# One-hots of fetched tiles made by comparisons on VectorE in place of squares and relu on ScalarE

**Profile.** One profiled execution on the slowest core, in us unless ns is written; L12 is line 12 of the kernel. 1 busy time (PEld: TensorE's weight loads), 2 busy tenths in 40 slices (PEclk: granted clock), 3 DMA queues, 4 the chain that ended last, 5 costly groups with the idle time before them and its releaser, 6 DMA issues.

```text
span 1719.0 us, 26839 instructions
## 1 busy us (share of the span) xinstructions
PE 1327.2 (77%) x7381; PEld 1206.4 (70%) x7381; DVE 1049.1 (61%) x2851; ACT 908.6 (53%) x1515; POOL 1265.1 (74%) x1330
## 2 busy tenths in 40 slices
PE   2005577769889988998889888888889988998857
PEld 1005577769778877887778777787778877887747
DVE  6997567756555556555555555555556555555547
ACT  4995333346555555555555555555555555555514
POOL 7677777777777777777777777777777777777770
PEclk9999967769998999999999999999999999899978
DMA  6112344432223222222322222222222222322251
GB/s 120 24 25 65 112 125 129 126 89 65 66 66 79 65 65 66 65 65 64 80 71 66 65 65 65 65 70 75 66 65 65 65 65 66 83 67 65 58 116 40
DMA packets 86857, 125.65 MB, mean 73 GB/s; under 512 B 28796, under 2 KB 38763, under 8 KB 85463
## 3 DMA queue, kind: packets, MB, share of 16 engines
q0 software_dynamic: 41984, 45.50, 15.9%
q1 hardware_dynamic: 43109, 78.08, 14.4%
q10 hardware_dynamic: 1650, 1.04, 0.3%
HBM read 121.09 MB, written 3.42 MB: 72 GB/s over the span
## 4 chain that ended last, share of the span: by engine, by line
POOL 67%; issue 23%; DVE 6%; PE 2%; DMA 1%; POOLq 0%; SPq 0%; DVEq 0%
POOL ring L572 65%; DVE early L881 4%; POOL early_x L538 2%; DMA ring<-node_table,e_src 1%; PE psum L1354 1%; PE psum L1355 1%; DMA sums<-in_dst 0%; PE psum L1272 0%; POOLq L569 0%; SPq L370 0%; DVE sums L1076 0%; DVE e_dst L794 0%; POOLq L570 0%; DVE least L770 0%; DVE most L771 0%
## 5 line engine op out<-in xcount | busy, mean ns | idle before, releaser
L572 POOL DMA_INDIRECT ring<-node_table,e_src x1184 | 1134.1, 958 | 360.9 <-issue 360.6
L1293 PE MATMUL psum<-table_hi,node_hot 128*128 128x462 f32 x1792 | 691.1, 386 | 0.0
L1293 PE MATMUL psum<-table_lo,node_hot 128*128 128x462 f32 x1792 | 676.8, 378 | 0.0
L1272 PE MATMUL psum<-ring 128*128 128x120 f32 x2368 | 347.2, 308 | 203.3 <-DVE ring L1087 193.1
L1272 PEld LDWEIGHTS psum<-ring 128*128 128x128 f32 x2368 | 321.1, 218 | 234.8 <-DVE ring L1087 221.6
L696 ACT ACTIVATE node_hot<-early,minus_ids 128x256 fp32r<-128x256 f16 x896 | 370.0, 493 | 14.3 <-DMA early<-key_rows 8.5
L1293 PEld LDWEIGHTS psum<-table_hi,node_hot 128*128 128x128 f32 x1792 | 347.3, 194 | 38.7
L1293 PEld LDWEIGHTS psum<-table_lo,node_hot 128*128 128x128 f32 x1792 | 345.4, 193 | 39.1
L961 DVE TENSOR_TENSOR psum<-e_w,ring 128x8 f32<-128x8 f32 x148 | 27.8, 188 | 489.4 <-DMA ring<-node_table,e_src 489.4
L662 ACT ACTIVATE ring<-attr 128x512 f32<-128x512 f32 x148 | 93.2, 630 | 425.8 <-DVE attr L964 425.8
L699 ACT ACTIVATE node_hot<-node_hot,ones 128x1792 fp32r<-128x1792 f32 x128 | 229.5, 1793 | 4.2
(11 more groups left out here) (160 smaller groups left out, 753.0 us busy)
## 6 DMA issues: line engine op xcount, KB each, us to landing
attr<-in_edge_attr SPq DMA_DIRECT2D x73, 512.0 KB
ring<-node_table,e_src POOLq DMA_INDIRECT x1184, 2.5
src_all<-in_src SPq DMA_DIRECT2D x8, 1024.0 KB
early<-key_rows SPq DMA_DIRECT2D x32, 256.0 KB, 3.9
early<-in_edge_attr SPq DMA_DIRECT2D x64, 128.0 KB
early<-in_edge_attr SPq DMA_DIRECT2D x16, 256.0 KB, 2.7
early_x<-degree_rows SPq DMA_DIRECT2D x2, 1568.0 KB, 14.6
early_x<-in_x,early_idx POOLq DMA_INDIRECT x128
```

What stands on the lines that cost most here:

```text
L572: nc.gpsimd.indirect_dma_start(out=feat[:, u, j, D:BLOCK], out_offset=None, in_=table, in_offset=bass.IndirectOffsetOnAxis(ap=e_src[:, c + ...
L1272: last = nc.tensor.matmul(to[:, 0:3 * WINDOW], features[:, j, 0:2 * D], hots[:, j].rearrange("p k n -> p (k n)"), start=(j == 0), stop=(j ...
L1293: last = nc.tensor.matmul(pick_ps[k % 2], node_hot[:, k, a], part[:, a * SPLIT:(a + 1) * SPLIT].rearrange("p b c -> p (b c)"), start=a == ...
```

**Timings so far.**

| | before |
|---|---|
| median of 3 runs | 1719.83 us (1719.23 to 1721.87) |
| profiled execution | 1720.84 us, span 1719.0 us |
| TensorE (PE) busy | 1327.2 us, 77% |
| GpSimd (POOL) busy | 1265.1 us, 74% |
| VectorE (DVE) busy | 1049.1 us, 61% |
| ScalarE (ACT) busy | 908.6 us, 53% |
| mean granted TensorE clock | 0.931 |

**Task.**

```python
seg = lambda v: jax.ops.segment_sum(v, dst, num_segments=n)
xs = x[src]
deg_w = jnp.maximum(seg(edge_weights), 1.0)
deg_c = jnp.maximum(seg(jnp.ones_like(edge_weights)), 1.0)
norm = edge_weights / jnp.sqrt(deg_w[src] * deg_w[dst])
gcn = seg(norm[:, None] * xs) @ Wgcn + bgcn
sage = x @ Wsage_s + seg(xs) / deg_c[:, None] @ Wsage_n + bsage
agg_w = seg(edge_weights[:, None] * xs)
gin = ((1.0 + gin_eps) * x + agg_w) @ Wgin + bgin
gconv = x @ Wgc1 + agg_w @ Wgc2 + bgc
eop = seg(edge_weights[:, None] * jax.nn.relu(xs + edge_attr)) @ Wedge + bedge
mixed = jnp.einsum('k,knd->nd', weights, jnp.stack([gcn, sage, gin, gconv, eop]))
out = layernorm(x + mixed)
```

**Modification.** VectorE writes each one-hot with one comparison of the keys against a column of identities (`is_equal`), seven for a pair of tiles; ScalarE's squares and relu go, and with them the semaphore between them. The constant column changes its sign. VectorE makes a pair at the end of the slot ahead of the one that uses it; the first pair of all is made in slot 0. The last turn is taken out of VectorE's loop, as it has no following turn.

```diff
-        minus_ids = sb("minus_ids", [P, SPLIT])
+        ids = sb("ids", [P, SPLIT])
...
-            nc.gpsimd.iota(minus_ids[:], [[-1, SPLIT]], base=0, channel_multiplier=-SPLIT,
+            nc.gpsimd.iota(ids[:], [[1, SPLIT]], base=0, channel_multiplier=SPLIT,
...
-                def hot_nodes(s, n, k, half, pair):
-
-                    made = v * (2 * UNITS) + n * 2 + pair
-                    to, tile = node_hot[:, 2 * pair:2 * pair + 2], half * HALF + 2 * pair
-                    act.wait_ge(key_loaded[k], (v * ROUNDS + s + 1) * 16)
-                    act.wait_ge(picked, made * 2 + 2)
-                    for a in range(SPLIT):
-                        last = nc.scalar.activation(to[:, :, a], keys_of[k][:, tile:tile + 2], ACT.Square, bias=minus_ids[:, a:a + 1])
-                    last.then_inc(node_far, 1)
-                    act.wait_ge(node_far, made + 1)
-                    nc.scalar.activation(to, to.bitcast(F32), ACT.Relu, bias=ones[:, 0:1], scale=-2.0).then_inc(node_hot_made, 1)
-
                 def turn(s, begun=True):
                     for m in range(TURN_CHUNKS * SLOTS):
                         c, r = s * TURN_CHUNKS + m // SLOTS, m % SLOTS
-                        hot_nodes(s, 2 * c + r // 2, m // SLOTS, r // 2, r % 2)
                         late_chunk(EARLY_STEPS + s * TURN_STEPS + m // UNROLL, m % UNROLL)
...
-                act.wait_ge(rows_spread, v * 32 + 1)
                 turn(0, begun=False)
...
+                def hot_nodes(s, k, p):
+
+                    made = v * (2 * UNITS) + (s * TURN_CHUNKS + k) * SLOTS + p
+                    to = node_hot[:, 2 * (p % 2):2 * (p % 2) + 2]
+                    dve.wait_ge(key_loaded[k], (v * ROUNDS + s + 1) * 16)
+                    dve.wait_ge(picked, made * 2 + 2)
+                    for a in range(SPLIT):
+                        last = nc.vector.tensor_scalar(to[:, :, a], keys_of[k][:, 2 * p:2 * p + 2], ids[:, a:a + 1], None, ALU.is_equal)
+                    last.then_inc(node_hot_made, 1)
...
-                def turn(s, begun=True):
+                def turn(s, begun=True, following=True):
...
                         if m == 0 and not begun:
                             add_early(EARLY - 1, EARLY - LAG + 1)
+                            dve.wait_ge(rows_spread, v * 32 + 1)
+                            hot_nodes(s, 0, 0)
...
                         if r == 2 and (begun or m > SLOTS):
                             add_unit(2 * c - 1, c - 1, i * UNROLL + u - LAG + 1)
+                        if r < SLOTS - 1:
+                            hot_nodes(s, m // SLOTS, r + 1)
+                        elif m < SLOTS:
+                            hot_nodes(s, 1, 0)
+                        elif following:
+                            hot_nodes(s + 1, 0, 0)
...
-                with dve.Fori(1, ROUNDS) as s:
+                with dve.Fori(1, ROUNDS - 1) as s:
                     turn(s)
+                turn(ROUNDS - 1, following=False)
```

More of the change, by code:

```diff
@@ L319, in build @@
         key_bias_set, key_row_step = sem("key_bias_set"), sem("key_row_step")
-        node_far, node_hot_made, picked = sem("node_far"), sem("node_hot_made"), sem("picked")
+        node_hot_made, picked = sem("node_hot_made"), sem("picked")
         pick_taken, pick_summed = sem("pick_taken"), sem("pick_summed")
@@ L653, in _ @@
             act.sem_inc(relu_g, 2)
-            act.sem_inc(node_hot_made, 1)
             act.sem_inc(rows_spread, 1)
@@ L757, in _ @@
             dve.sem_inc(pick_taken, 2)
+            dve.sem_inc(node_hot_made, 1)
             nc.vector.memset(zero[:], 0.0).then_inc(zero_ready, 1)
```

**Predicted.** The prediction took GpSimd, with its row gathers, to bound the kernel. Nothing removed lay on the path and VectorE had room for the comparisons, so the sum on the path was 0: 1720 us, between 1716 and 1727 us.

**After the run.** Change in run time: +3.2%.

The kernel after takes 1774.48 us (median of 8 runs, 1772.35 to 1777.12) against 1719.91 us before (8 runs). The ratio is 1.0318, with a 95% interval from 1.0306 to 1.0329: slower by 54.6 us. The profiled execution after has a span of 1769.7 us, 50.7 us more than the 1719.0 us before.

What follows compares the result with a forecast made beforehand.

Steps and rivals of the forecast that it cites:

- GpSimd's gathers bound the kernel: Where the change acts: chain 67% GpSimd, 23% issue; GpSimd never waited for a buffer, a slot of eight gathers about 10.06 us.
- What leaves ScalarE is worth nothing: Eight ScalarE instructions leave each slot; ScalarE is not in the chain that ended last, so nothing removed lies on the path.
- VectorE has room for the comparisons: VectorE waited 3.6 us a slot for gathers; one slot in four may run late, absorbed by the four-deep ring.
- the price: Seven VectorE comparisons of 256 elements, some 0.2 to 0.3 us each: 1.4 to 2.1 us a slot, 3.0 us at most.
- GpSimd's own pace stays: Gathers keep their time: one under VectorE's 0.69 us comparison took 0.94 us, like its neighbours.
- The way to the other side: 896 comparisons stretch GpSimd's gathers 0.02 us each, adding 18 us, about 1738 us; chance of slower by over 0.2%: 0.14.

**Why the prediction was wrong.**

The main cause: VectorE's new comparisons, `tensor_scalar` instructions with their one tensor input and their output in SBUF, shut GpSimd's gathers out in 40 of their 128 runs, and the gathers set the pace of the kernel. 40 gathers wait for the rest of a run of seven comparisons, mostly 1.3 to 1.5 us each, and the gathers' busy time grows from 1134.1 to 1186.0 us (1002 ns a gather in place of 958): 51.9 us, where the kernel lost 54.6 us. The 40 waits alone are 56 us; short waits elsewhere fell by some 4 us. The same comparisons with one input out of PSUM, in the same place on the same engine, took 1717.31 us, the time of the kernel before (ratio 1.0003). The kernel before with seven comparisons a slot that nobody reads took 1792.09 us.

- *GpSimd's gathers bound the kernel, one after the other, with no wait for a buffer.* Right. Also after the change GpSimd is idle only for 0.3 us of issue ahead of each gather, and over seven kernels the span less the gathers stays between 583.6 and 586.5 us.
- *What leaves ScalarE is worth nothing.* Right: ScalarE's busy time fell from 908.6 to 320.6 us, and with the comparisons in the form with an input out of PSUM the time did not move.
- *VectorE has room for the comparisons.* Right, and the price was near: seven in 1.92 us where none waits, up to 2.4 us with waits, against an estimate of 1.4 to 2.1 us. VectorE still waited 2.2 us for gathers in each of 103 slots.
- *GpSimd's own pace stays, since a gather that ran under one comparison of 1024 elements took 0.94 us.* This step failed: the gathers' mean went from 958 to 1002 ns. The comparison read was one of 16 in the first steps of the kernel before, and it was one of the three under which no gather was longer than 0.95 us; its gather had begun 0.09 us ahead of it. Others in that trace show either engine held up (timeline before; start, duration, instruction). The last line shows a gather beside the addition of 256 elements with two inputs from which the prediction took its price:

```profile
268.55 1.34 POOL L572 DMA_INDIRECT ring<-node_table,e_src  x1 [0.30 <-issue]
...
268.38 0.69 DVE L980 TENSOR_SCALAR early<-early 128x1024 f32<-128x1024 f32 x1
...
278.61 0.95 DVE L980 TENSOR_SCALAR early<-early 128x1024 f32<-128x1024 f32 x1 [0.18 <-issue]
...
909.77 1.01 POOL L572 DMA_INDIRECT ring<-node_table,e_src  x1 [0.31 <-issue]
```

  A gather that began 0.17 us into the comparison took 1.34 us, and another comparison took 0.95 us in place of 0.69 us under a gather. Thirteen of the 16 overlap a gather of 1.01 us or more. The addition, with both inputs in SBUF, held gathers too: it ran from 909.54 to 909.97 us, and of 62 gathers in that trace that began under such an addition 61 ended 0.81 to 0.82 us after it, 52 of them at 1.01 to 1.17 us. The evidence lay in the trace, and one row of it was taken for all.
- *The way to the other side: comparisons that hold up the gathers, at 0.02 us each, 1738 us.* That comparisons hold up gathers was right, with too small a chance and a third of its size: 51.9 us over 896 comparisons are 0.058 us each. It does not come as a small share of each comparison, but as 40 long waits, each lasting until the run of comparisons ends. The 16-bit keys, which the prediction named with it, are not the reason by themselves: the form with an input out of PSUM reads the same keys and cost nothing.

The page "SBUF — State Buffer" of the Trainium skill, section "Who interferes with whom", says that VectorE in a two-port mode, which `tensor_scalar` can enter, and GpSimd exclude each other, and that an instruction with at most one SBUF input outside those modes does not contend. The runs agree: 1002 ns a gather beside the `tensor_scalar` form, 955 ns beside the form with an input out of PSUM. The mode itself is in no trace. The section also has it that whichever issues first holds the port for its whole instruction, the other waiting. The trace differs there: the gather at 909.47 us had begun 0.35 us ahead of the comparisons and still waited for all seven. That is by the trace's records, which do not show at what point of its 0.94 us a gather needs the port.

What stays open is which engine waits in a given slot. In the kernel after the gather lost under 40 of 128 runs of comparisons, 39 of them under three of the turn's eight pairs. A kernel that moved those pairs by 0.3 us kept 38 such waits and took 1776.02 us, so it is not the moment in the gather alone. What the comparisons read and write is not it either: in the kernel with the comparisons that nobody reads all of them read and wrote the same place, and 56 gathers were held, again only in every second slot. The place among the chunk's eight gathers goes along with it: of the 62 runs that began under a chunk's fifth gather none held one, and of the 62 in the other slots that began under its seventh 39 did. Slot and place were not tried apart.

**What to carry to other kernels.**

Where GpSimd issues gathers back to back and sets the pace, free time on VectorE is not free for every instruction: here comparisons with a scalar, from SBUF to SBUF, were paid in gathers, and the same work with one operand in PSUM was not. One input in SBUF is not the mark by itself: in the kernel before, 134 gathers began under an instruction that sums 455 elements to 65 from SBUF to SBUF (`tensor_reduce`), and none took over 0.96 us. So look at the gathers beside each form. Here the slower form cost 412 ns in place of 371 ns on an engine with room, and saved all 54.6 us. To judge an overlap from a trace, take every instance and look at both engines' durations, since one pair that passes unharmed says little.

**What the runs showed of the hardware that was not expected.**

- A gather that is shut out stays out for the rest of a run of VectorE instructions, not for one of them: it ended 0.13 us after the last of seven in the instance at 909.47 us (2.40 us in place of 0.94 us). Of the 40 gathers 30, which had begun at least 0.17 us ahead of the comparisons, ended 0.12 us after them; the other ten, which began with them or under them, ended 0.82 us after them. With a small copy into PSUM between the comparisons most of these gathers took 1.33 or 1.65 us, and the kernel 1746.64 us in place of 1774.48 us, but five gathers were still held to the end of the run.
- In the other 88 runs of comparisons the gather takes its usual 0.94 us and VectorE is the one that waits: seven comparisons then take up to 2.4 us in place of 1.92 us.
- The form from SBUF to SBUF gained little at this size: seven comparisons of 256 elements took 1.92 us without waits, and 2.40 us with an input out of PSUM.
- An addition of 256 elements with both inputs in SBUF held gathers that began under it until 0.82 us after its end. A product of 455 elements with one input in PSUM did not: 130 gathers began under it in the kernel before, and none took over 0.96 us.
